# Attention rounds of two units in seven slots, with TensorE's weighing moved behind the next scores

### Which function is being tuned?

```
x = x + tanh(g_xattn[0]) * L0_xattn(layernorm(x), ctx, ctx, mask)        # 16 heads, masked
x = x + tanh(g_ffn[0])   * L0_ffn(layernorm(x))
x = x + tanh(g_xattn[1]) * L1_xattn(layernorm(x), ctx, mask)             # one head
x = x + tanh(g_ffn[1])   * L1_ffn(layernorm(x))      # 16 heads, no mask, then 8 experts, top 2
x = x + tanh(g_xattn[2]) * L2_xattn(layernorm(x), ctx, mask)             # 16 heads of width 64
x = x + tanh(g_ffn[2])   * L2_ffn(layernorm(x))      # 16 heads, rotary, causal, then 8 experts, top 2
x = x + tanh(g_xattn[3]) * L3_xattn(layernorm(x), ctx, ctx, mask)        # 16 heads, causal
x = x + tanh(g_ffn[3])   * L3_ffn(layernorm(x))      # 8 experts, top 1

# inside one of the four attentions with heads of width 8
scores = einsum('bhqd,bhkd->bhqk', q, k) / sqrt(8)      # with or without a mask
attn   = softmax(scores, axis=-1)
ctx    = einsum('bhqk,bhkd->bhqd', attn, v)
out    = ctx.reshape(B, S, 128) @ Wo + bo
```

### What was edited?

A pass is now a round of two units and has seven slots in place of ten. On TensorE the order in a round is S(2j, 2j+1), W(2j-2), T(2j-1), W(2j-1), T(2j); W(2j) thus stands behind the next round's scores. `keep_warm` now stands three times behind T(2j) as well (not in round 2), and not ahead of W(2j); behind T(2j-1) and ahead of W(2j-1) it stays, in the last round too. On VectorE `normed_context(0)` gets a slot of its own behind the subtraction of unit 5. ScalarE and GpSimd keep the order of their instructions. The same numbers of products, copies and elementwise instructions are issued, but for the warm ones: 21 in place of 18 in each phase of a stream.

```diff
-WARM_CENTRE, WARM_MEAN, WARM_PROJ, WARM_HEADS = 4, 4, 3, (1, 2)
+WARM_CENTRE, WARM_MEAN, WARM_PROJ, WARM_HEADS = 4, 4, 3, (1, 2, 3)
...
-        UNITS = 8
+        UNITS, ROUNDS = 8, 4
...
-            for k in range(UNITS + 1):
-                if k % 2 == 0 and k < UNITS:
-                    yield from scores(k // 4, k // 2 % 2)
+            for j in range(ROUNDS + 1):
+                if j < ROUNDS:
+                    yield from scores(j // 2, j % 2)
                 else:
                     yield from idle(3)
-                if k >= 1:
-                    transposes(k - 1)
-                warm = 1 <= k < UNITS and k != 5
-                if warm:
+                if j >= 1:
+                    weigh(2 * j - 2)
+                yield
+                if j >= 1:
+                    transposes(2 * j - 1)
                     keep_warm(s, WARM_HEADS[0])
                 yield
-                if warm:
+                if j >= 1:
                     keep_warm(s, WARM_HEADS[1])
-                if k >= 1:
-                    weigh(k - 1)
+                    weigh(2 * j - 1)
+                yield
+                if j < ROUNDS:
+                    transposes(2 * j)
+                    if j != 2:
+                        keep_warm(s, WARM_HEADS[2])
                 yield
...
-            for k in range(UNITS + 1):
-                yield from idle(3)
-                if k >= 1:
-                    a.wait_ge(*c.next("probsT"))
-                    a.activation(s.probsT[:, (k - 1) % 2, :], s.TP[:, :], ACT.Copy).then_inc(*c.give("probsT_taken"))
-                yield
-                if k < UNITS:
-                    a.wait_ge(*c.next("shifted"))
-                    a.activation(s.probs[:, k % 2, :], s.probs[:, k % 2, :], ACT.Exp).then_inc(*c.give("exped"))
...
+            for j in range(ROUNDS + 1):
+                if j >= 1:
+                    exped(2 * j - 1)
+                yield from idle(4)
+                if j >= 1:
+                    taken(2 * j - 1)
+                yield
+                if j < ROUNDS:
+                    exped(2 * j)
+                yield
+                if j < ROUNDS:
+                    taken(2 * j)
                 yield
...
-            yield from idle(5 * (UNITS + 1) + 2)
+            yield from idle(7 * (ROUNDS + 1) + 2)
...
+            for j in range(ROUNDS + 1):
                 yield from idle(2)
...
+                if j < ROUNDS:
+                    maximum(2 * j)
+                yield
+                if j < ROUNDS:
+                    shifted(2 * j)
+                yield
+                if j < ROUNDS:
+                    maximum(2 * j + 1)
+                yield
+                if j < ROUNDS:
+                    shifted(2 * j + 1)
+                yield
+                if j in (2, 4):
+                    normed_context(j // 2 - 1)
                 yield
```

More of the change, by code:

```diff
@@ L569, in heads_act, with taken, exped @@
                 yield
-            for k in range(UNITS + 1):
-                yield from idle(3)
-                if k >= 1:
-                    a.wait_ge(*c.next("probsT"))
-                    a.activation(s.probsT[:, (k - 1) % 2, :], s.TP[:, :], ACT.Copy).then_inc(*c.give("probsT_taken"))
-                yield
-                if k < UNITS:
-                    a.wait_ge(*c.next("shifted"))
-                    a.activation(s.probs[:, k % 2, :], s.probs[:, k % 2, :], ACT.Exp).then_inc(*c.give("exped"))
+            def taken(k):
+                a.wait_ge(*c.next("probsT"))
+                a.activation(s.probsT[:, k % 2, :], s.TP[:, :], ACT.Copy).then_inc(*c.give("probsT_taken"))
+            def exped(k):
+                a.wait_ge(*c.next("shifted"))
+                a.activation(s.probs[:, k % 2, :], s.probs[:, k % 2, :], ACT.Exp).then_inc(*c.give("exped"))
+            for j in range(ROUNDS + 1):
[4 more added lines that the diff above has]
+                    taken(2 * j - 1)
+                yield
+                if j < ROUNDS:
[3 more added lines that the diff above has]
+                    taken(2 * j)
                 yield
@@ L636, in normed_context, with maximum, shifted @@
                    .then_inc(*c.give("context_normed"))
-            for k in range(UNITS + 1):
-                yield from idle(2)
-                if k < UNITS:
-                    dve.wait_ge(*c.next("scores"))
-                    if k >= 2:
-                        dve.wait_ge(*c.next("probsT"))
-                    p3 = s.probs[:, k % 2, :].rearrange("p (a k) -> p a k", k=SEQ)
-                    s3 = (s.SA, s.SB)[k % 2][:, :].rearrange("p (a k) -> p a k", k=SEQ)
-                    link(c, dve.tensor_reduce(s.mx[:, k % 2, :], s3, AX.X, ALU.max))
-                yield
-                if k < UNITS:
-                    dve.tensor_tensor(p3, s3, s.mx[:, k % 2, :].unsqueeze(2).to_broadcast([P, 8, SEQ]), ALU.subtract)\
-                       .then_inc(*c.give("shifted"))
-                if k == 5:
-                    normed_context(0)
-                yield
-                if k == UNITS:
-                    normed_context(1)
+            by_head = lambda t: t.rearrange("p (a k) -> p a k", k=SEQ)
+            def maximum(k):
+                dve.wait_ge(*c.next("scores"))
+                if k >= 2:
+                    dve.wait_ge(*c.next("probsT"))
+                link(c, dve.tensor_reduce(s.mx[:, k % 2, :], by_head((s.SA, s.SB)[k % 2][:, :]), AX.X, ALU.max))
+            def shifted(k):
+                dve.tensor_tensor(by_head(s.probs[:, k % 2, :]), by_head((s.SA, s.SB)[k % 2][:, :]),
+                                  s.mx[:, k % 2, :].unsqueeze(2).to_broadcast([P, 8, SEQ]), ALU.subtract)\
+                   .then_inc(*c.give("shifted"))
+            for j in range(ROUNDS + 1):
+                yield from idle(2)
+                if j < ROUNDS:
+                    maximum(2 * j)
+                yield
+                if j < ROUNDS:
+                    shifted(2 * j)
+                yield
+                if j < ROUNDS:
[6 more added lines that the diff above has]
+                    normed_context(j // 2 - 1)
                 yield
```

### What does the profiler show before the change?

One profiled execution on the slowest core, in us unless ns is written; L12 is line 12 of the kernel. 1 busy time (PEld: TensorE's weight loads), 2 busy tenths in 40 slices (PEclk: granted clock), 3 DMA queues, 4 the chain that ended last, 5 costly groups with the idle time before them and its releaser, 6 DMA issues.

```text
span 1340.8 us, 24787 instructions
## 1 busy us (share of the span) xinstructions
PE 1140.1 (85%) x9592; PEld 891.0 (66%) x9592; DVE 616.2 (46%) x1438; ACT 520.5 (39%) x1219; POOL 333.4 (25%) x312
## 2 busy tenths in 40 slices
PE   5897978988799997979896897989799988888894
PEld 4565665666567786868465787856577766866662
DVE  3545645346434437372654646355433344344332
ACT  2544516345255533232341232325344454143241
POOL 1021044210331534221112411120504261321322
PEclk9898978988799987979886798979799988588697
DMA  9100001000332240000000100000113130000122
GB/s 326 36 1 1 2 2 47 2 0 2 85 117 57 76 170 13 5 1 1 1 2 5 44 1 1 0 1 2 45 59 87 53 114 2 3 31 1 32 85 66
DMA packets 54034, 52.93 MB, mean 39 GB/s; under 512 B 6817, under 2 KB 49313, under 8 KB 53025
## 3 DMA queue, kind: packets, MB, share of 16 engines
q1 hardware_dynamic: 48800, 40.85, 9.4%
q0 software_dynamic: 5120, 10.50, 2.6%
HBM read 34.02 MB, written 17.30 MB: 38 GB/s over the span
## 4 chain that ended last, share of the span: by engine, by line
PE 74%; DVE 13%; POOL 5%; issue 4%; ACT 2%; DMA 1%; SPq 0%; POOLq 0%; DVEq 0%; ACTq 0%
PE bank L1560 6%; PE bank L1548 6%; PE bank L506 5%; PE bank L1546 5%; PE bank L324 4%; PE bank L495 4%; PE bank L287 4%; PE bank L304 3%; PE bank L843 3%; PE bank L482 3%; PE bank L1570 3%; DVE mx L646 2%; POOL small L362 2%; PE bank L473 2%; PE bank L806 2%
## 5 line engine op out<-in xcount | busy, mean ns | idle before, releaser
L362 POOL TENSOR_TENSOR small<-small,neghalf 128x4 f32<-128x4 f32 x56 | 56.5, 1018 | 543.3 <-DVE small L384 351.8
L646 DVE TENSOR_REDUCE mx<-bank 128x8 f32<-128x512 f32 x128 | 88.2, 689 | 111.7 <-PE bank L482 109.5
L1560 PEld LDWEIGHTS bank<-wmoe,otx 128*128 128x128 f32 x764 | 103.2, 191 | 51.6 <-issue 40.2
L1233 POOL DMA_INDIRECT yg<-ybuf,posi x80 | 76.4, 955 | 217.0 <-DMA ybuf<-otx 190.5
L574 ACT ACTIVATE probsT<-bank 128x512 f32<-128x512 f32 x128 | 73.9, 597 | 110.8 <-PE bank L495 108.1
L1560 PE MATMUL bank<-wmoe,otx 128*128 x764 | 105.9, 276 | 4.2 <-DVE otx L1662 1.8
L495 PE MATMUL bank<-csb,probs 128*128 128x128 f32 x512 | 87.1, 307 | 23.1 <-ACT probs L578 22.9
L506 PEld LDWEIGHTS bank<-vblk,probsT 128*64 128x64 f32 x2048 | 76.7, 148 | 43.1 <-issue 32.4
L506 PE MATMUL bank<-vblk,probsT 128*64 128x18 f32 x2048 | 88.4, 222 | 19.1 <-DVE upd L633 17.0
L1207 POOL DMA_INDIRECT xbuf<-rows,posi x80 | 78.0, 975 | 67.6 <-DVE ebi L1194 37.4
L287 PE MATMUL bank<-warm_x,warm_w 128*128 128x224 bf16 x540 | 94.4, 279 | 0.0
(11 more groups left out here) (271 smaller groups left out, 2142.1 us busy)
## 6 DMA issues: line engine op xcount, KB each, us to landing
ybuf<-otx SPq DMA_DIRECT2D x122, 64.0 KB
xblk<-xbuf SPq DMA_DIRECT2D x26, 256.0 KB, 3.1
wmoe<-in_w_moe SPq DMA_DIRECT2D x3, 2048.0 KB, 9.9
wmoe<-in_w_moe SPq DMA_DIRECT2D x1, 3072.0 KB, 10.8
xbuf<-otx SPq DMA_DIRECT2D x2, 1472.0 KB, 21.0
wmoe<-in_w_moe SPq DMA_DIRECT2D x1, 1536.0 KB, 13.5
xbuf<-rows,posi POOLq DMA_INDIRECT x80, 2.2
yg<-ybuf,posi POOLq DMA_INDIRECT x80
```

What stands on the lines that cost most here:

```text
L362: g.tensor_tensor(s.col(1)[:, at:at + PC], s.col(0)[:, at:at + PC], neghalf[:, 0:PC], ALU.pow)\
L646: link(c, dve.tensor_reduce(s.mx[:, k % 2, :], s3, AX.X, ALU.max))
L1560: mm = pe.matmul(YB[:, 0:P], aT[:, na % 3, ch * P:(ch + 1) * P], wmoe[:, bass.ds(e * (H * P) + at, P)], start=(ch == 0), stop=(ch == H - 1))
```

### What were the times without the change?

| what | before |
|---|---|
| median of 3 runs | 1344.55 us (1343.49 to 1349.97) |
| the profiled execution | 1342.6 us |
| its span, first to last instruction | 1340.8 us |
| TensorE busy | 1140.1 us, 85% of the span |
| VectorE, ScalarE, GpSimd busy | 616.2, 520.5, 333.4 us |
| mean granted clock of TensorE | 0.873 of 2.4 GHz |

### What did the forecast say?

TensorE, holding 74% of the chain that ended last, was taken as the bound. Gains of 10.4, 2 and 31.8 less a tail loss of 5.8 made 38.4 us off 1342.6: 1304.2, 1306 as median, stated as 1305; range 1292 to 1324.

### Faster or slower?

The kernel now needs 3.3% less time.

The changed kernel takes 1300.75 us (median of 4 runs, 1295.69 to 1301.44); the kernel before, in the same session, 1344.02. The ratio is 0.967, with a 95% interval of 0.964 to 0.971: 3.3% faster. The profiled execution took 1301.4 us with a span of 1299.6, against a span of 1340.8 before. In this document medians are of all runs and ratios of the fast ones alone, which leaves out one run of 1317.01 us (no warm products) and one of 1585.38 us (filler, no other warm products).

A forecast was written before the change was run, and what follows sets the result against it.

The forecast's parts named there:

- Third round: Third to fourth scores: W(4) behind the scores, no stand VectorE ends, clock 1.00; 86.8 to 55.0 us, gain 31.8.
- First round: First to second scores: W(0) and its warm products leave the way; 1.3 us a phase, gain 10.4, bounds 0 and 14.
- Second round: Second to third scores: 7.74 us for 7.88, 6.77 without masks; gain 2.6, of which 2 kept, bounds 0 and 5.
- Tail: Fourth scores to projection: takes in W(4), last transposes get warm products; 11.33 us against 10.61, loss 5.8, bounds 3 and 9.
- slower: TensorE's short waits pull the clock down in the rounds; one such round a phase costs 53 us: 1358; chance 4%.
- A wait of over 0.5 us ahead of the masks: Sign of being wrong: a new wait for subtractions of over 0.5 us before the masks.
- no gain, as the wait only changes its place: Both normed_context(0) delay VectorE's maximum of unit 6; third round stays as long, 6.6 us off: 1338; chance 4%.

The follow-up runs named there:

- point 3: Kernel before with W(4) of both streams behind the last scores and stream 1's subtraction of unit 5 ahead of stream 0's normalisation, nothing else: 1321.86 us.
- point 6: Kernel before with eight warm products for each stream ahead of W(4), filling TensorE's stand there: 1334.44 us.
- point 9: Changed kernel plus ten warm products per stream ahead of T(0), without those behind T(6) and T(7) and ahead of W(7): 1283.71 us.
- point 8: Changed kernel without the warm products behind T(2j): 1301.0 us; without any warm products in these attention phases: 1301.87 us.
- point 1: Kernel before with one move, W(4) of both streams behind the last scores, VectorE's order unchanged: 1344.90 us.
- point 5: Changed kernel with VectorE's normalisation of stream 0 put back ahead of stream 1's subtraction of unit 5: 1302.30 us.
- point 10: Changed kernel plus ten warm products per stream ahead of T(0), without any other warm products in the rounds: 1286.28 us.
- point 2: Kernel before with only VectorE's swap, stream 1's subtraction of unit 5 ahead of stream 0's normalisation: 1346.65 us.
- point 4: Changed kernel with W(4) put back ahead of the last scores: 1310.62 us.

### Why was the prediction right, and where it was off?

Forecast 1305, measured 1300.75; the sum was 38.4 us in the phases, measured 44.3. Of the 5.9 more, 3 were lost outside the phases, so the time came closer to the forecast than the stretches did.

- **Third round, 31.8 forecast, 30.4 measured.** The step held: no stand ahead of W(4), clock 1.00, W(4) finds its context ready. Point 3 shows that the two moves make all of it, point 6 that 14.5 us of what the old stand cost, tails included, were clock. The rounds are a little longer than forecast (7.18 for 7.05, 6.66 for 6.34). By the prediction's own prices the first is 7.09 (5.55, 0.49 and 1.05), and no step of it leads to 6.34. Stream 1's subtraction ends 5.46 us after the scores (54.32 and 1.29, less 50.15), and TensorE takes it up 0.15 later. Without masks that wait stands ahead of the scores of both streams, so all 1.05 us of them follow it (in the second phase from 146.04, on the row below, to 147.09); at 6.34 the forecast let some run ahead. The 30.4 hold 9.3 of W(4)'s own work (point 6), which the forecast, too, booked as a loss in the tail.

```profile
146.04 1.12 PE L482 MATMUL bank<-qx,qk 32*64 32x256 f32 x32 [0.62 <-DVE probs L663]
```

- **First round, 10.4 forecast, 13.3 measured.** The masks come 1.5 us sooner in the first phase (1.7 forecast). They cost 2.10 us with their scores there (42.73 less 40.63), and not part of 3.75, since the clock was back by then. The forecast took this phase for all eight, but they differ. Four gain 1.1 to 1.4 us, as forecast; three gain 2.7, 2.7 and 3.7, where the old first round ran at 0.61 to 0.69; and the second phase loses 1.0, from 6.90 at 1.00 to 7.89 at 0.64. That the sum came out near is in part luck of the clock.
- **Second round, 2 forecast, 2.8 measured.** Rounds of 7.42 where 7.74 was walked, and one phase where the low clock reached in (8.59 at 0.73), as allowed for.
- **Tail, a loss of 5.8 forecast, 2.2 measured.** This is the term that was mis-sized: 11.33 us a phase walked, 10.88 measured. The two Ws take 1.04 (57.33 to 58.37), not 1.16, when nothing stands between them. And the walk let stream 1's W(6) start 1.47 behind its T(6), which put T(7) 6.95 after the scores. In the trace this W(6) starts at 63.31 (the row below, its half of the x32 at 62.83), 1.30 behind that T(6) at 62.01, no wait is shown, and T(7) comes 6.54 after the scores (63.87 less 57.33). The 1.47 was a distance on a TensorE that was busy throughout, thus an upper bound of the latency: where TensorE did wait, stream 0's W(6) came 1.35 behind its T(6) (point 9, 60.66 to 62.01).

```profile
63.31 0.63 PE L506 MATMUL bank<-vblk,probsT 128*64 128x18 f32 x16
```

- The same term hides a second thing. The old tails ran partly at low clock, 84.9 in sum where 80.9 is the sum at 1.00 (points 6 and 8). At equal clock the change costs the tail 6.2 us, and the clock gives 4.0 back.
- **The rival "slower"** (short waits pull the clock down in the rounds) did not come. The Trainium skill, "TensorE: Matmul & The Clock Gate", section "A second HAM failure mode: psum-queue depth-cycling", would have the clock swing between bursts of this kind. In the changed kernel it is 1.00 in all eight third rounds and seven of the second, with waits up to 0.62 us for subtractions. Behind longer single waits the clock did fall: 2.14 us (point 1, 0.68), 1.32 (point 5, 0.86), 1.03 with no warm products behind the transposes (point 10, 0.53). But such a wait does not always cost clock: 1.42 us in both phases without masks of point 3 cost none, and the second phase of point 10, with the same waits as its fourth, held 1.00. The waits of 0.62 and 0.60 us in the changed kernel stand ahead of the last scores of the two phases without masks. A wait of over 0.5 us ahead of the masks was the prediction's own sign of being wrong; here it cost some tenths of a us and no clock.
- **The rival "no gain, as the wait only changes its place"** did not come either. But point 1 is close to it: with W(4) alone in the old frame the wait moves to the masks, and no time is won. The prediction walked the round with the new order of VectorE and did not say what hangs on it: all of the gain in the old frame, some 3 us in the new one (point 5).

What bounds a round now: in the second, 7.42 us, TensorE's own work, as it is busy throughout. In the third the 7.18 us are VectorE's two maxima and subtractions of both streams (to 5.46), then stream 1's masks and the scores of both, while VectorE waits for them. TensorE's fillers and weighs fit beside that. The next step would be scores that need not wait for the last subtraction; it was not tried.

### What carries over to other kernels?

When an engine stands for a late input, ask what ready work is queued behind it, and move that ahead; then find which instruction becomes the next to wait, on which engine, and mend that in the same edit, since either half alone can be worth nothing (1347 and 1345 us, together 1322 in the old frame). How much a move is worth can hang on what else has changed: in the new frame undoing W(4)'s move cost 10 us, and undoing the swap 3. Compare stretches at equal clock before calling a difference the edit's, and take latencies from places where the engine did wait: a distance on a busy engine is only an upper bound. A long wait of TensorE that cannot be removed can be filled with warm products where they delay nothing; here twenty of them a phase brought 9 us in the stretches.

### What did the runs show of the hardware?

- The same untouched first round took different times in the profiled executions of two kernels by clock alone. In the kernel before it was 9.36 us at 0.82 in the first phase; with both moves in the old frame, whose first phase is the same up to there, it is on this row, a window, 10.97 at 0.69:

```profile
35.92:46.89 10.97, 8.11 (x91) 4.86 (x83) 5.25 (x8) 4.35 (x8) 0.00 (x0) 0.69 0.01 3
```

- The sum of the first rounds over the phases rose so by 5 us and more in points 1, 3 and 6, and not in point 2. The Trainium skill, same page, section "What's actually happening", says that the length of the slow stretch at a kernel's start differs from run to run for the same kernel. No trace here shows that of a stretch in the middle of one: each kernel has one profiled execution, and the changed kernel two, which agree to 0.1 us in every sum. The runs of the kernel before do spread, from 1335 us at a mean clock of 0.874 to 1351 at 0.861. So whether the first rounds differ by kernel or by execution, and what sets their clock, stays open.
- The same stand does not always cost clock. In the kernel before, 1.55 and 0.67 us ahead of W(4) were followed by scores at 1.2 GHz in the first phase, and the sixth phase, with the same two stands, held 1.00 through its third round (911.85 to 921.50; its stands are on the rows below). One of 1.34 us in the first phase of point 4 cost none, and 0.86 to 0.90 was the clock of the round in four other phases with that stand. What differs between them was not settled.

```profile
917.58 0.65 PE L506 MATMUL bank<-vblk,probsT 128*64 128x18 f32 x16 [1.55 <-DVE upd L633]
...
918.90 0.65 PE L506 MATMUL bank<-vblk,probsT 128*64 128x18 f32 x16 [0.67 <-DVE upd L633]
```
